# Residual additions of the second stage moved from VectorE to GpSimd in a four-stage fused block kernel

## The edit

GpSimd makes the addition into X for tiles 0 to 13, in the group after the tile's own: the even tile's behind the first low part and the root for stage A, the odd tile's behind the third low part. VectorE keeps the scaling for all tiles, and the additions of tiles 14 and 15. Stage C's statistics wait for the additions of the tiles that they read.

```diff
@@ GpSimd
+            def down_add(j):
+                pool.wait_ge(b_scaled, j + 1)
+                nc.gpsimd.tensor_tensor(tile_of(X, j), tile_of(X, j), b_tmp[j % 2], ALU.add).then_inc(b_add, 1)
+
             def b_group(g):
                 more, n0, n1 = g + 1 < PAIRS, 2 * g + 2, 2 * g + 3
                 h_low(g, 0)
                 if more:
                     root("a", n1, 1)
+                if g:
+                    down_add(2 * g - 2)
                 h_low(g, 1)
                 h_low(g, 2)
+                if g:
+                    down_add(2 * g - 1)
                 h_low(g, 3)
@@ VectorE, b_down(j)
                 V.tensor_tensor(b_tmp[t % 2], bank(6 + t % 2), ds_bc[:, :], ALU.mult).then_inc(b_scaled, 1)
+
+            def b_last_add(j):
+                if j == NT - 2:
+                    dve.wait_ge(b_add, NT - 2)
                 dve.wait_ge(b_scaled, j + 1)
-                V.tensor_tensor(tile_of(X, j), tile_of(X, j), b_tmp[t % 2], ALU.add).then_inc(b_add, 1)
+                V.tensor_tensor(tile_of(X, j), tile_of(X, j), b_tmp[j % 2], ALU.add).then_inc(b_add, 1)
@@ VectorE, stage C
                 if on(k + 4):
+                    dve.wait_ge(b_add, k + 5)
                     stats("c", k + 4, u)
...
             dve.wait_ge(b_gu, C0 * PAIRS)
+            dve.wait_ge(b_add, TPB)
             stats("c", 0, 0)
...
             b_down(NT - 2)
+            b_last_add(NT - 2)
             b_down(NT - 1)
+            b_last_add(NT - 1)
```

## What the kernel has to compute

```python
x = x + xattn_fp8(layernorm(x), ctx)                 # stage A
g = einsum('th,ih->ti', layernorm(x), gate_w) * gate_s
u = einsum('th,ih->ti', layernorm(x), up_w) * up_s
x = x + einsum('ti,hi->th', silu(g) * u, down_w) * down_s     # stage B, inner width 1408
x = x + masked_attention(layernorm(x), ctx)          # stage C
x = x + hadamard_quantised_ffn(layernorm(x))         # stage D, inner width 2048
```

## Where the time went without the edit

| quantity | before |
| --- | --- |
| median of 3 runs | 712.69 us (712.39 to 718.94) |
| the profiled execution's own time | 715.43 us |
| its span | 713.5 us |
| mean granted TensorE clock | 0.988 of full speed |
| busy in 166 to 209 us (43 us of stage B): PE | 40.86 us |
| the same: VectorE (DVE) | 40.81 us |
| the same: ScalarE (ACT) | 29.55 us |
| the same: GpSimd (POOL) | 12.58 us |
| busy in 252 to 295 us: PE | 42.02 us |
| the same: VectorE | 31.49 us |
| the same: GpSimd | 8.68 us |

### Profiler output for the unedited kernel

The page is one execution under the profiler, slowest core; times in us unless marked ns, Lnnn a source line. Parts: engine busy times, 40 slices in busy tenths (PEclk is TensorE's granted clock), DMA queues, the critical chain, the costliest instruction groups (busy, mean ns, idle before and its releaser), DMA issues.

```text
span 713.5 us, 12395 instructions
## 1 busy us (share of the span) xinstructions
PE 651.8 (91%) x4086; PEld 375.6 (53%) x4086; DVE 586.1 (82%) x1331; ACT 471.1 (66%) x965; POOL 363.2 (51%) x277
## 2 busy tenths in 40 slices
PE   1689799999999999997999999897999999999996
PEld 0366566656666666752444444453554555544543
DVE  6889899999998988366888975786988888888775
ACT  3747467766776556375877842575877888778734
POOL 2023132223232413166676730068999999899970
PEclk9999999999999999998999999998999999999999
DMA  9981333333231422718999951354567665665621
GB/s 213 248 266 23 82 93 85 103 92 103 76 111 23 111 68 67 251 23 234 260 290 261 207 116 30 65 84 74 98 125 118 126 125 103 133 132 111 111 60 45
DMA packets 173130, 88.21 MB, mean 124 GB/s; under 512 B 150546, under 2 KB 152594, under 8 KB 172052
## 3 DMA queue, kind: packets, MB, share of 16 engines
q1 hardware_dynamic: 167188, 71.94, 44.6%
q10 hardware_dynamic: 3408, 11.27, 5.0%
q0 software_dynamic: 2480, 4.33, 3.4%
HBM read 51.20 MB, written 4.19 MB: 78 GB/s over the span
## 4 chain that ended last, share of the span: by engine, by line
PE 34%; DVE 28%; issue 12%; ACT 12%; POOL 6%; DMA 5%; SPq 2%; POOLq 0%; DVEq 0%; ACTq 0%
PE ps L1721 7%; PE ps L1816 7%; PE ps L1798 6%; PE ps L1736 5%; DMA arena<-arena 4%; DVE y_sm L1544 4%; PE ps L1874 3%; DVE X L1130 3%; POOL arena L548 2%; POOL arena L549 2%; DVE arena L1221 2%; DVE ps L1504 2%; ACT arena L911 2%; PE ps L1673 2%; ACT arena L894 2%
## 5 line engine op out<-in xcount | busy, mean ns | idle before, releaser
L1721 PE MATMUL ps<-arena 128*128 128x256 f16 x1408 | 161.3, 274 | 10.7 <-DVE arena L1221 5.5
L1721 PEld LDWEIGHTS ps<-arena 128*128 128x128 f16 x1408 | 136.1, 98 | 37.1 <-DVE arena L1221 8.9
L476 POOL TENSOR_TENSOR arena<-arena 128x256 f16<-128x256 f32 x88 | 57.6, 673 | 181.8 <-ACT arena L651 181.3
L1874 PE MATMUL ps<-arena 128*128 128x512 bf16 x512 | 119.6, 383 | 5.8 <-ACT arena L863 3.7
L548 POOL TENSOR_TENSOR arena<-arena 128x1024 f32<-128x1024 f32 x44 | 103.7, 2357 | 33.0 <-DVE arena L1518 26.8
L549 POOL TENSOR_TENSOR arena<-arena 128x1024 f32<-128x1024 f32 x44 | 104.0, 2363 | 0.0
L1874 PEld LDWEIGHTS ps<-arena 128*128 128x128 bf16 x512 | 48.1, 98 | 66.0 <-DVE arena L1510 8.0
L1736 PE MATMUL ps<-arena 128*128 128x512 f16 x352 | 78.6, 380 | 3.6 <-POOL arena L476 3.5
L644 ACT ACTIVATE arena<-ps,gs 128x256 f32<-128x256 f32 x88 | 40.6, 465 | 51.9 <-PE ps L1721 51.8
L1798 PE MATMUL ps<-arena 128*128 128x512 f16 x256 | 59.5, 388 | 6.1 <-DMA arena<-arena 5.8
L1946 PE MATMUL ps<-arena 128*128 128x512 bf16 x256 | 59.8, 379 | 1.5 <-ACT arena L941 1.5
(11 more groups left out here) (165 smaller groups left out, 1199.9 us busy)
## 6 DMA issues: line engine op xcount, KB each, us to landing
arena<-in_ctx_t SPq DMA_DIRECT2D x7, 1024.0 KB, 6.2
arena<-in_wg_t SPq DMA_DIRECT2D x16, 256.0 KB, 3.9
arena<-in_wu_t SPq DMA_DIRECT2D x16, 256.0 KB, 4.6
arena<-in_wd_t SPq DMA_DIRECT2D x16, 256.0 KB, 5.1
arena<-in_ctx_n SPq DMA_DIRECT2D x4, 1024.0 KB, 10.2
arena<-in_wu_t ACTq DMA_DIRECT2D x4, 1024.0 KB, 5.8
arena<-in_wd_t ACTq DMA_DIRECT2D x4, 1024.0 KB, 6.8
out_x<-X SPq DMA_DIRECT2D x16, 256.0 KB, 2.5
```

What stands on the lines that cost most here:

```text
L476: nc.gpsimd.tensor_tensor(hl[:, c, at:at + 2 * P], b_h[n % 4], hh[:, c, at:at + 2 * P], ALU.subtract).then_inc(b_hl_r, 1)
L1721: last = M(bank(n % 2)[:, 2 * P * i:2 * P * i + 2 * P], W[:, b, c * P:c * P + P], part[:, b, at:at + 2 * P], start=(b == 0 and part is xhT ...
L1874: last = M(bank(2 * (n % 2) + i), d_qT[u][:, b, :], W[:, b, D * n:D * n + D], start=(b == 0), stop=(b == KD - 1))
```

## On the chip

New time over old: 1.0072, so slower.

The changed kernel takes 720.68 us (median of 8 runs, 719.22 to 721.74) against 714.61 us before (8 runs, 712.39 to 718.94). The ratio is 1.0072, with a 95% interval of 1.0052 to 1.0092: about 5 us slower (the two medians alone are 6.1 us apart). The profiled execution took 721.74 us, with a span of 719.9 us.

A forecast was written before the change was run, and what follows sets the result against it. Stage B was taken to be bounded by TensorE and VectorE in turn. From 712.7 us, 2.5 us gained and 5.5 us lost gave 715.7 us; the prediction was 715.5 us, range 709 to 721 us.

The forecast's parts named there:

- VectorE instructions that meet a GpSimd addition are held up by it: Middle of stage B's groups: a VectorE tensor_scalar meeting a running GpSimd operation waits until it ends; up to 1.7 us per group.
- the removed VectorE additions are mostly off the chain: Stage B: of 14 VectorE additions removed, 9.7 us busy, most only let VectorE idle longer while TensorE's down products end the wait.
- The forecast gain: Group ends of stage B: one VectorE addition saved at each of three or four ends, 2 to 3 us gained.
- a GpSimd addition of 512 columns takes about 1.2 us: GpSimd's 14 new additions: about 1.2 us each, estimated from 2.36 us for 1,024 columns.
- the even tile's addition gets in ahead of the normalisation: Behind GpSimd's root: the addition likely starts first and holds the normalisation L1025, on the chain, for about 1.1 us.
- the odd tile's addition holds the scales about 0.6 us: Near VectorE's scales in a group: the addition can hold them about 0.6 us longer than a low part does.
- VectorE's relief and slack would absorb half of a 10 us cost: Over six groups: holds of up to 1.7 us each, 10 us, half absorbed, leaving 5 to 6 us lost.
- the forecast sum: Whole kernel: 712.7 us before, less 2.5 us gained, plus 5.5 us lost, gives 715.7 us.

## Afterwards

### Why the prediction was right, and where its sizes were off

The forecast was 715.5 us, slightly slower, within 709 to 721 us; measured were 720.68 us, near the upper end. Of the 5.2 us between the two, 1.9 us are the kernel before itself, whose median was 712.69 us over 3 runs and 714.61 us over 8; the rest is in the terms below. The main cause of the loss is the one it named: VectorE instructions that meet a GpSimd addition are held up by it, on the chain of waits in the middle of the groups 1 to 6 of the second stage. In the changed kernel these holds sum to 7.8 us: the normalisation (L1025 of before) 1.33 to 1.42 us instead of 0.55 in three groups, 2.4 us; the two scale instructions (L1088, L1097) 3.8 us; the rounding (L1116) 1.20 instead of 0.69 us in three groups, 1.5 us. With the same additions moved to places where VectorE runs statistics or operations with one operand in PSUM (the memory into which TensorE writes), the holds were gone, and the kernel took 713.36 us, 0.9988 [0.9973, 1.0002] of before.

- That the removed VectorE additions are mostly off the chain: right. The forecast gain was one addition at three or four group ends, 2 to 3 us. It was had at two ends, 0.73 us each: the chain of before passes through VectorE's scaling of the down product at two ends only, at 118.85 and 188.44 us. With the additions moved, all of these holds gone and VectorE 8.9 us less busy, the kernel was about 0.9 us faster, which is within the noise.
- That a GpSimd addition of 512 columns takes about 1.2 us, from 2.36 us for 1,024: right, 1.27 us measured.
- That the even tile's addition gets in ahead of the normalisation and holds it 1.1 us in each of six groups: it held it 0.8 to 0.9 us, in three. In groups 1 and 3 VectorE was in a 2.28 us reduction, which is not lengthened, and in group 6 in its work on the mask, so the addition was over first. GpSimd's even additions alone cost only 0.24% [0.02, 0.46].
- That the odd tile's addition holds the scales about 0.6 us: right, 0.55 to 0.6 us in each of the six groups, and 0.3 us more in the last. With GpSimd making only the odd additions, the kernel was at 1.0089 [1.0071, 1.0108].
- That VectorE's relief and slack would absorb half of a 10 us cost: this was the term that was mis-sized. Holds of 7.8 us arose, and of these only one, 0.87 us at the normalisation of group 5, left no lag behind. The others, 6.9 us, passed on whole. Less the relief of 1.5 us, and with some 0.7 us of smaller delays, the lag between the traces grows by 6.1 us over the second stage, where the forecast sum left 3.0 us.
- A hold that wasn't foreseen is the rounding's, 0.5 us in three groups: it meets a low part that was there before, because the hold ahead of it moved the two together.

That GpSimd's queue itself ran late is not the cause. The down products waited for GpSimd's low parts 3.5 us in both kernels, nothing in the trace of the changed kernel waits for an addition, and the moved additions load the queue just as much. What did change is that the gate and up products waited longer for VectorE: the first row is of the page of before and the others of the page of after, L1721 and L1737 being the gate and up products and L1752 the down products. With the additions moved, the gate and up products idled 10.2 us, of which 5.1 us for VectorE.

```profile
L1721 PE MATMUL ps<-arena 128*128 128x256 f16 x1408 | 161.3, 274 | 10.7 <-DVE arena L1221 5.5
...
L1737 PE MATMUL ps<-arena 128*128 128x256 f16 x1408 | 161.6, 274 | 16.1 <-DVE arena L1229 10.9
...
L1752 PE MATMUL ps<-arena 128*128 128x512 f16 x352 | 78.6, 379 | 3.6 <-POOL arena L476 3.5
```

The holds fit what the Trainium skill says in "SBUF — State Buffer", section "Who interferes with whom": GpSimd's ports to SBUF, the on-chip memory that holds X, are the second pair of VectorE's; a tensor_scalar in its two-port mode and GpSimd block each other, an instruction with two operands in SBUF contends with a GpSimd instruction that reads SBUF, and a reduction or one with at most one such operand does not. The durations agree: tensor_scalar 1.33 us instead of 0.55, tensor_tensor 1.20 instead of 0.69, reduction 0.67 us, and, with the additions moved, the operation with one operand in PSUM 1.53 us for two, both unchanged. Which mode an instruction ran in, no run here shows. The page's "Issue order, not op shape, decides who blocks" fits the 0.22 us by which the addition was ahead of the normalisation.

Still open is by how much the odd additions alone are cheaper than the full change, if at all. The traces say by 1.5 us over the second stage (a lag of 4.6 against 6.1 us) and the medians by 0.9 us (719.75 against 720.68 us), while the ratios to the kernel before (1.0089 and 1.0072) have the other order and overlapping intervals. That it is so near has one counted reason, two more holds of the rounding, 1.0 us. That a hold would also vanish if the VectorE instruction were rewritten in a form with one operand and no second port was not tried.

### What to carry to other kernels

Work given to GpSimd is not free because GpSimd is idle: ask what VectorE does in the very microsecond it runs. A tensor_scalar on four values per partition, 0.17 us alone, took up to 1.12 us beside an addition of 1.27 us, and on the chain such a hold comes in full. Compare VectorE's busy time with what was taken from it: 9.7 us removed and 1.3 us gone says that the rest came back as holds. If the move is to be kept, start the GpSimd operation from a semaphore that marks the start of a stretch of reductions, statistics or PSUM operands on VectorE; here that took the loss away, but brought less than 2 us, since only two of the removed additions stood on the chain of waits.

### What the runs showed of the hardware

- A VectorE tensor_scalar is held as long on 4 values per partition as on 512: beside an addition that started just ahead of it, the small one took 1.12 us instead of 0.17 and the large one 1.42 us instead of 0.55.
- A VectorE tensor_tensor with both operands in SBUF that starts 0.02 us behind a GpSimd one takes 1.20 us instead of 0.69, while that one keeps its 0.67 us; the next GpSimd one, which starts while VectorE's still runs, takes 1.12 us.
- A GpSimd addition of 128x512 fp32 takes 1.27 us with two different operands and 1.04 us with the same one twice. The former is 1.8 times VectorE's 0.69 us; the Trainium skill, in "GPSIMD Engine Reference", section "Engine selection", puts the factor at about 2 for two inputs, and the trace agrees.
